# Order of VectorE's work in a one-head cross attention: statistics ahead of the row maximum, query ahead of the fetch

**Trace summary.** One profiled execution on the slowest core, in us unless ns is written; L12 is line 12 of the kernel. 1 busy time (PEld: TensorE's weight loads), 2 busy tenths in 40 slices (PEclk: granted clock), 3 DMA queues, 4 the chain that ended last, 5 costly groups with the idle time before them and its releaser, 6 DMA issues. The chain is left out here.

```text
span 1862.0 us, 38737 instructions
## 1 busy us (share of the span) xinstructions
PE 1689.8 (91%) x15103; PEld 691.8 (37%) x15103; DVE 1576.1 (85%) x2286; ACT 1382.5 (74%) x2669; POOL 319.1 (17%) x585
## 2 busy tenths in 40 slices
PE   7948989999999999998999999999988998779993
PEld 3512222332233233223322222222234555657872
DVE  3798999989999998988899999999947886668877
ACT  3706979889988988997899999999975653534543
POOL 0910101111121102101101001010013444300002
PEclk9957999999999999999999999999999999889995
DMA  4000000000000000100000000000001000000001
GB/s 132 1 1 1 2 1 2 2 2 1 2 1 2 2 2 1 66 28 1 2 2 1 1 2 2 1 2 2 2 28 54 1 1 1 1 1 1 1 1 46
DMA packets 12690, 18.64 MB, mean 10 GB/s; under 512 B 1856, under 2 KB 10560, under 8 KB 12256
## 3 DMA queue, kind: packets, MB, share of 16 engines
q1 hardware_dynamic: 11664, 14.78, 2.4%
q10 hardware_dynamic: 848, 1.38, 0.3%
HBM read 14.07 MB, written 2.10 MB: 9 GB/s over the span
## 5 line engine op out<-in xcount | busy, mean ns | idle before, releaser
L907 DVE TENSOR_REDUCE mxp<-ps_m 128x2 f32<-128x1024 f32 (+1 forms) x960 | 1088.2, 1188 | 92.7 <-PE ps_m L710 91.3
L842 ACT ACTIVATE work<-ps_s 128x512 f32<-128x512 f32 x1856 | 1010.7, 599 | 133.9 <-PE ps_s L723 86.4
L737 PE MATMUL ps_av<-work,vst 128*32 128x256 f32 x7424 | 596.1, 393 | 11.7 <-ACT avs L849 11.1
L710 PE MATMUL ps_m<-k_stack,qa 48*128 48x512 f16 (+1 forms) x2048 | 379.9, 368 | 24.3 <-DVE mxp L907 23.5
L723 PE MATMUL ps_s<-qb,k_stack 50*128 50x512 f16 x1856 | 365.7, 383 | 30.7 <-ACT work L842 24.9
L737 PEld LDWEIGHTS ps_av<-work,vst 128*32 128x32 f32 x7424 | 147.3, 108 | 347.1 <-ACT work L842 259.0
L723 PEld LDWEIGHTS ps_s<-qb,k_stack 50*128 50x128 f16 x1856 | 109.5, 92 | 423.2 <-ACT work L842 406.7
L710 PEld LDWEIGHTS ps_m<-k_stack,qa 48*128 48x128 f16 x2048 | 105.5, 95 | 66.8 <-DVE mxp L907 56.4
L568 POOL TENSOR_SCALAR mtmp<-negm 128x16 f32<-128x16 f32 x32 | 8.2, 255 | 531.3 <-DVE negm L912 531.1
L822 ACT COPY qb<-ps_s 128x1024 f16<-128x1024 f16 x32 | 32.6, 1020 | 48.3 <-PE ps_s L662 48.3
L1365 PE MATMUL pbank<-k_stack,pxh 128*128 128x512 f16 x128 | 48.7, 381 | 7.6 <-DVE x_res L1647 5.3
(11 more groups left out here) (394 smaller groups left out, 2079.1 us busy)
## 6 DMA issues: line engine op xcount, KB each, us to landing
x_res<-in_x SPq DMA_DIRECT2D x4, 512.0 KB, 13.9
w_experts<-in_w_experts SPq DMA_DIRECT2D x1, 2048.0 KB, 7.9
out<-x_res SPq DMA_DIRECT2D x8, 256.0 KB, 2.1
v_rows<-in_ctx_c SPq DMA_DIRECT2D x1, 1664.0 KB, 12.3
ctx_n<-in_ctx_n SPq DMA_DIRECT2D x1, 1248.0 KB, 7.4
work<-in_ctx_t SPq DMA_DIRECT2D x1, 784.0 KB, 11.1
w_qkv<-in_w_qkv ACTq DMA_DIRECT2D x1, 768.0 KB, 11.2
w_qkv<-in_w_qkv SPq DMA_DIRECT2D x1, 768.0 KB, 4.3
```

The source lines that it names most:

```text
L710: m = pe.matmul(ps_m[:, b, e, col:col + width], qa[n % 3][e * HALF:e * HALF + MAXROWS, j, a, :], STACKS[g][e * HALF:e * HALF + MAXROWS, gr ...
L737: m = pe.matmul(ps_av[32 * h:32 * h + 32, cols], vst[n % 2][:, t, h, :], pbuf[(tau[n] + t) % 2][:, h, cols], start=(t == 0 and half == 0), ...
L842: a.activation(pbuf[g % 2][:, h, :], ps_s[:, b, :], ACT.Exp, scale=factor).then_inc(s["exp"], 1)
L907: v.tensor_reduce(dst, src, AX.X, ALU.max).then_inc(s["mred"], 1)
```

**Old kernel.**

| | before |
|---|---|
| median of 3 runs | 1863.65 us (1862.64 to 1863.79) |
| the profiled execution: time, span | 1863.79 us, 1862.0 us |
| granted TensorE clock, mean | 0.957 |
| PE busy | 1689.8 us (91%) |
| DVE busy | 1576.1 us (85%) |
| ACT busy | 1382.5 us (74%) |
| POOL busy | 319.1 us (17%) |

**Task.**

```python
def xattn(x, text, Wq, bq, Wk, bk, Wv, bv):      # on the layer norm of x
    q = x @ Wq + bq
    k, v = text @ Wk + bk, text @ Wv + bv
    return softmax(q @ k.T / sqrt(256)) @ v      # added to x

def ffn(x, weight, bias):                        # on the layer norm of x
    x8, sx = quant_fp8(x)                        # scale from max |x|
    w8, sw = quant_fp8(weight)                   # scale from max |weight|
    return x8 @ w8.T * sx * sw + bias            # added to x
```

**Change tried.** In the loop of VectorE the body of `extremes(n)` becomes the end of `add(n)`, so that the statistics of tile n-1 stand ahead of `maximum(n+1)` instead of behind it. `query(n+2)` moves ahead of `fetch(n+3)` and `ffn_weights(n)`. The seven steps of `ffn_weights` are told to five iterations instead of seven: the clip and the two operations on the exponent become one helper, `steps_of`, in iteration 3. The instructions and their operands are the same ones.

```diff
+def steps_of(v, c, src, mg):
+
+    c(v.tensor_scalar(src, src, FP8_MAX, -FP8_MAX, ALU.min, ALU.max))
+    c.wait()
+    c(v.tensor_scalar(mg.bitcast(I32), src.bitcast(I32), 0x7F800000, None, ALU.bitwise_and))
+    c.wait()
+    c(v.tensor_scalar(mg, mg, 2.0 ** -6, 1.5 * 2.0 ** 20, ALU.max, ALU.mult))
+    c.wait()
+
+
@@ cross_one_head, vector
             def add(n):
                 v.wait_ge(s["y"], n + 1)
                 v.tensor_tensor(x[:, n, :], y, x[:, n, :], ALU.add).then_inc(s["o"], 1)
-
-            def extremes(n):
                 v.wait_ge(s["o"], n + 1)
                 v.bn_stats(st[:, n, :], x[:, n, :]).then_inc(s["o2"], 1)
                 v.tensor_reduce(xmax[:, n:n + 1], x[:, n, :], AX.X, ALU.max).then_inc(s["o2"], 1)
                 v.tensor_reduce(xmin[:, n:n + 1], x[:, n, :], AX.X, ALU.min).then_inc(s["o2"], 1)
...
             def ffn_weights(n):
                 if n == 1:
                     fp8_scale(v, w, wf_peak[:, :], wf_scale[:, :], wf_inv[:, :])
+                    w.wait()
                 if n == 2:
                     w(v.tensor_scalar(wf[:, :, :], wf[:, :, :], wf_scale[:, :], None, ALU.mult))
+                    w.wait()
                 if n == 3:
-                    w(v.tensor_scalar(wf[:, :, :], wf[:, :, :], FP8_MAX, -FP8_MAX, ALU.min, ALU.max))
+                    steps_of(v, w, wf[:, :, :], wm[:, :, :])
                 if n == 4:
-                    w(v.tensor_scalar(wm[:, :, :].bitcast(I32), wf[:, :, :].bitcast(I32), 0x7F800000, None, ALU.bitwise_and))
+                    w(v.tensor_tensor(wf[:, :, :], wf[:, :, :], wm[:, :, :], ALU.add))
+                    w.wait()
                 if n == 5:
-                    w(v.tensor_scalar(wm[:, :, :], wm[:, :, :], 2.0 ** -6, 1.5 * 2.0 ** 20, ALU.max, ALU.mult))
-                if n == 6:
-                    w(v.tensor_tensor(wf[:, :, :], wf[:, :, :], wm[:, :, :], ALU.add))
-                if n == 7:
                     w(v.tensor_tensor(wfq[:, :, :], wf[:, :, :], wm[:, :, :], ALU.subtract))
-                if 1 <= n <= 7:
                     w.wait()
...
                     add(n - 1)
                 if n + 1 < T:
                     maximum(n + 1)
-                if n > 0:
-                    extremes(n - 1)
+                if n + 2 < T:
+                    query(n + 2)
                 if n + 3 < T:
                     fetch(n + 3)
                 ffn_weights(n)
-                if n + 2 < T:
-                    query(n + 2)
             add(T - 1)
-            extremes(T - 1)
```

**After the run.** The edit cost 0.84% of the run time.

| | before | after |
|---|---|---|
| median, same chip | 1863.72 us (1862.64 to 1865.17) | 1880.30 us (1880.02 to 1883.88) |
| ratio after/before | | 1.0084, 95% interval 1.0072 to 1.0096 |
| the profiled execution: time, span | 1863.79 us, 1862.0 us | 1883.8 us, 1882.0 us |
| granted TensorE clock, mean | 0.957 | 0.956 |
| PE, DVE, ACT busy | 1689.8, 1576.1, 1382.5 us | 1696.5, 1576.6, 1379.9 us |

The changed kernel is 16.6 us slower by the medians. No engine has 16 us more to do: VectorE, whose instructions were reordered, has 0.5 us more in a span 20 us longer, and TensorE 6.7 us.

A forecast was written before the change was run, and what follows sets the result against it. The prediction took VectorE's new cycle, 11.54 us against 10.45, to bound the loop, with TensorE's 10.3 us beneath. +14 us for the cycle and +4 us for the weights' steps gave +18 us, 1882 us, range 1873 to 1889.

The forecast's parts named there:

- TensorE paces the loop before, with VectorE idle 1.8 us per iteration: Loop before the change: TensorE's third transposition recurs every 10.45 us without idling; VectorE idles 0.23, 0.29 and 1.00 us.
- The strongest way to the other side: VectorE's idle 1.8 us swallow the statistics' 0.97 us, TensorE stays the pace, time remains 1863.7 us; chance within 0.2% 0.05.
- The query's wait for ScalarE now stays empty: VectorE before the query's low half: statistics and fetch no longer fill the wait for ScalarE, 2.49 us.
- The parts of the change were summed together, in one cycle: VectorE's loop: statistics ahead of maximum and fetch behind query counted in one cycle, +1.1 us per iteration, +14 us.
- The cycle was summed to 11.54 us: VectorE's new cycle: maximum 1.32, wait 2.49, query 0.61, fetch 1.32, low halves to add 4.78, statistics 1.02 us.
- The weights cost 4 us: Steps on the weights, about 0.4 to 0.7 us each, 3.8 us in all, now stand in VectorE's cycle: +4 us.
- 12 to 13 iterations, start and end unchanged: The +1.1 us applies in 12 to 13 iterations with add, maximum, query and fetch; loop's start and end taken as unchanged.

**Why the prediction was right.**

The main cause: the reordering turned VectorE's work from something TensorE's pace covered into a closed chain that sets the pace itself. The chain runs from the row maximum to ScalarE's exponentials and the query's high half, back to VectorE for the query's low half, the fetch of normalised rows, the low halves of the weights, the residual add and the statistics, and so to the next maximum; VectorE stands idle 2.51 us in it for ScalarE, because the fetch, which could fill that wait, now stands behind it. The loop's period went from 10.45 to 11.37 us in 13 of 15 periods (+12 us), and the steps on the weights, now inside that chain, added 4.1 us to five of them: 16.0 us of the 16.6 us measured, while the instructions stayed the same ones. With the query put back behind the fetch and the weights' steps, and the statistics left ahead of the maximum, the loop lost 2.0 us in place of 16.0. With only the weights' steps moved into VectorE's wait for ScalarE, their 4.1 us shrank to 0.4 us.

Point by point:

- **TensorE paces the loop before, with VectorE idle 1.8 us per iteration.** Right, but for a short stop: TensorE's profile shows no idle time, yet its distances hold 0.15 us per iteration at the third transposition of the weights (0.36 us behind a product where 0.21 is usual). VectorE's spare time did not protect the kernel: it came in pieces of 0.23 to 1.00 us at fixed places. The strongest way to the other side had been that this idle time swallows the 0.97 us of statistics. With the statistics ahead of the maximum, and fetch and weights left ahead of the query, it did nearly that: period 10.52 us, 2.0 us lost in the loop, 0.8 of them once, in the second period. That path was real for half of the change, and fell only because the query was moved too.
- **The query's wait for ScalarE now stays empty.** Right. VectorE stands idle 2.51 us in front of the query's low half, where it stood 0.29 us; the estimate had been 2.49 us.
- **The parts of the change were summed together, in one cycle.** Right, and needed, because both draw on the same slack, the 1.00 us that VectorE stood idle in front of the low halves. The statistics ahead of the maximum put 0.79 us between add and maximum (1.43 us from start to start for 0.64 us). Done without moving the query, they got 0.78 us back there, where the idle time fell from 1.00 to 0.22 us, while VectorE's next wait grew from 0.32 to 0.38 us: period 10.52 us. The query ahead of the fetch fills the same place with the fetch, 1.76 us from query to low halves for 1.61 us. Done with the statistics left behind the maximum it cost those 0.15 us: period 10.60 us. Together there is nothing left to give back: 0.79 + 0.15 = 0.94 us, measured 0.92 us, period 11.37 us.
- **The cycle was summed to 11.54 us; it measured 11.37 us.** This term was mis-sized by 0.17 us, about 2 us over 13 periods. Lengths of instructions were added where the distances of their starts count: query and fetch were taken as 0.61 + 1.32 = 1.93 us, while in the changed kernel the query starts at 1751.42 and the low halves at 1753.18, 1.76 us later. VectorE starts the next instruction before the last one's record ends: the pair of query operations is 0.61 us long, and the fetch starts 0.53 us after its start; the fetch, summed at 1.32 us, takes 1.23 from its start to that of the low halves. By the Trainium skill ("Perfetto Trace Analysis", section "DVE / Act Engine Instruction"), the profiled end includes the acknowledged write, while the next instruction may begin its prefetch when the one before has finished executing; the trace agrees with the overlap, 0.08 us at the query and 0.09 at the fetch.
- **The weights cost 4 us.** Right: 0.77, 0.52, 1.40, 0.72 and 0.73 us over the steady period, 4.1 us. Their packing into five iterations costs nothing of note: done alone, 0.3 us in the loop, and no difference in the medians that can be told from none (ratio 1.0006, 0.9996 to 1.0015). Where they stand is what counts.
- **12 to 13 iterations, start and end unchanged.** Right: 13 periods of the long kind; the first is 10.48 us and the last 10.52 us.

The sum was therefore 18 us for 16 us in the loop, the difference being for the most part the overlap of instructions.

The order matters this much because the engine takes its instructions as written: in the changed kernel the fetch does not pass the query that waits 2.51 us, though its inputs are there (put ahead of the query, with the statistics still ahead of the maximum, it starts 0.19 us after the maximum's last step and waits for nothing). The Trainium skill states this in "PSUM — Partial Sum Buffer", section "Engine vs sequencer instructions": the queues of ScalarE, VectorE and GpSimd are strictly first in, first out. The trace agrees: the fetch starts 0.53 us after the query.

**What to carry to other kernels.**

Before moving an instruction of an in-order engine, mark its waits and what now fills them: work that needs nothing belongs right behind the instruction that another engine is waiting for, and ahead of the one that waits for that engine's answer. Sum the whole new cycle by the distances of starts, not by lengths or by busy shares, and sum it with all moves of the change at once: two moves that cost 0.07 and 0.15 us per period alone cost 0.92 us together here. Work that is to be spread through a loop cost 0.07 us per iteration inside such a wait here, and 0.52 to 1.40 us, about its length, beside it.

**What the runs showed that was not expected.**

The engine that sets the pace can look the less busy one. In the steady period after the change VectorE is busy 8.26 of 11.37 us (73%), less than before (8.36 of 10.46 us, 80%), and TensorE 10.65 us (94%); it is VectorE's order that holds the loop, and TensorE that waits for it.

TensorE's own distances tell the whole account, at two places: where the first scores wait for the query's low half (0.87 us behind the transpositions before the change), and where the third transposition waits for the low halves of the weights (0.36 us before). With both moves it loses 0.22 and 0.69 us there. With the statistics alone ahead of the maximum it loses 0.23 us at the first and gains 0.15 at the second, as the stop there is gone (0.21 us). With the query alone ahead of the fetch and the weights' steps it loses nothing at the first and 0.14 at the second. So the statistics reach TensorE through the scores, a path that the prediction did not name; with the query left behind the fetch it costs 0.07 us per period.

The time ahead of the loop varies by some microseconds: the first maximum's last step starts at 1650.1 us in the profile before and between 1652.4 and 1655.0 us in the five others (the changed kernel and the four experiments), with the same instructions ahead of it. What makes this difference is not shown; the kernel before alone took from 1864.61 to 1868.85 us in the 21 runs beside the experiments. An effect of 2 us is read from the loop itself rather than from two spans.
